# Attention copies on VectorE, the last bias as a one-row product, and a reordered output projection in a four-layer graph network

### What does this kernel compute?

```python
def _L3_gnn_ref(x, w_qkv, w_proj, b_proj, ln_gamma, ln_beta, attn_mask):
    ...
    attn = jnp.einsum('bhnd,bhmd->bhnm', q, k) * scale
    attn = jnp.where(attn_mask[None, None] == 0, -jnp.inf, attn)
    attn = jax.nn.softmax(attn, axis=-1)
    o = jnp.einsum('bhnm,bhmd->bhnd', attn, v).transpose(0, 2, 1, 3).reshape(b, n, d)
    o = o @ w_proj + b_proj
    mu = jnp.mean(o, axis=-1, keepdims=True)
    var = jnp.mean(jnp.square(o - mu), axis=-1, keepdims=True)
    ln = (o - mu) * jax.lax.rsqrt(var + LN_EPS) * ln_gamma + ln_beta
    return o + ln
x = _layernorm(x + _L0_gnn_ref(x, adj, ...), axis=-1)
x = _layernorm(x + _L1_gnn_ref(x, adj, adj, ...), axis=-1)
x = _layernorm(x + _L2_gnn_ref(x, adj, ...), axis=-1)
x = _layernorm(x + _L3_gnn_ref(x, ..., adj), axis=-1)
```

### What does the change do?

DVE copies 10 of the 16 units of an attention layer instead of 5, and ACT 6 instead of 11. In the last layer the projection's bias is no longer added by DVE as it reads the bank: PE puts it into the bank by products of a row of ones with the bias row (high and low part), and ACT copies the bank out with a scale. In both attention layers the output projection waits for each piece of q_hi and of q_lo by itself, and does its products with q_hi ahead of those with q_lo. POOL adds the last shortcut before it computes the inverse root, where it did so after it. ORDER is another interleaving on ACT, DVE, PE and POOL, of which one line is shown here.

```diff
--- before.py
+++ after.py
@@ -60,7 +60,7 @@
 B_SLOTS = 2 * LAYER_SLOTS + 5
 PARTS = 3
 
-DVE_UNITS = (1, 4, 7, 10, 13)
+DVE_UNITS = (0, 1, 3, 5, 6, 8, 9, 11, 13, 14)
 
 
 def copies(n, dve):
@@ -84,33 +84,34 @@
 ORDER = dict(
     tensor="""
-        w*1 0*18 1*6 0*9 1*9 0*4 1*12 0*29 1*4 0*13 1*32 0*8 1*3 0*12 1*3 0*1 1*1 0*2 1*3 0*9 1*9 0*3 1*5 0*3
...
+        w*1 0*6 1*6 0*12 1*12 0*13 1*9 0*29 1*3 0*6 1*1 0*7 1*23 0*8 1*1 0*1 1*14 0*5 1*3 0*6 1*1 0*9 1*8 0*1
...
@@ -144,6 +145,8 @@
         m_half = sb("m_half", [P, RT])
         zero = sb("zero", [P, 1])
         zeros = sb("zeros", [P, P], f16)
+        ones = sb("ones", [1, P], f16)
+        bp_hi, bp_lo = sb("bp_hi", [1, D], f16), sb("bp_lo", [1, D], f16)
 
 
 
@@ -208,8 +211,8 @@
         chunk_loaded = [sem(f"loaded_{ms[0]}") for ms in CHUNKS]
         b0_loaded, rows_loaded, vecs_loaded, w_set, w_hi_s, w_lo_s, id_s, half_s = (
             sem(n) for n in ("b0_loaded", "rows_loaded", "vecs_loaded", "w_set", "w_hi_done", "w_lo_done", "ident_ready", "half_ready"))
-        gru_bias, qk_bias_mask3, mask2_ready, zeros_ready = (
-            sem(n) for n in ("gru_bias_ready", "qk_bias_mask3_ready", "mask2_ready", "zeros_ready"))
+        gru_bias, qk_bias_mask3, mask2_ready, zeros_ready, bp_ready = (
+            sem(n) for n in ("gru_bias_ready", "qk_bias_mask3_ready", "mask2_ready", "zeros_ready", "bproj_row_ready"))
         passed = sem("passed")
 
         def settled(eng):
@@ -273,9 +276,37 @@
             wh, wl = w(m)
             for i in range(2):
                 c = slice((2 * j + i) * P, (2 * j + i + 1) * P)
+                o = bank[j][:, i * D:(i + 1) * D]
                 for k in range(KT):
-                    last = mm3(bank[j][:, i * D:(i + 1) * D], (act[0][:, k, c], act[1][:, k, c]),
+                    last = mm3(o, (act[0][:, k, c], act[1][:, k, c]),
                                (wh[:, k, :], wl[:, k, :]), k == 0, k == KT - 1)
+            return last
+
+        def out_product(pe, T, m, j, act, L):
+
+            wh, wl = w(m)
+
+            def o(i):
+                return T.HIGH[j][:, i * D:(i + 1) * D]
+
+            def c(i):
+                return slice((2 * j + i) * P, (2 * j + i + 1) * P)
+            if L == 1:
+                for i in range(2):
+                    nc.tensor.matmul(o(i), ones[:, :], bp_hi[:, :], start=i == 0, stop=False, skip_group_check=True)
+                    nc.tensor.matmul(o(i), ones[:, :], bp_lo[:, :], start=False, stop=False, skip_group_check=True)
+            for k in range(KT):
+                if j == 0:
+                    pe.wait_ge(T.S["of_hi"], 2 * L + k + 1)
+                for i in range(2):
+                    first = i == 0 and k == 0 and L == 0
+                    nc.tensor.matmul(o(i), act[0][:, k, c(i)], wh[:, k, :], start=first, stop=False, skip_group_check=True)
+                    nc.tensor.matmul(o(i), act[0][:, k, c(i)], wl[:, k, :], start=False, stop=False, skip_group_check=True)
+            for k in range(KT):
+                if j == 0:
+                    pe.wait_ge(T.S["of_lo"], 2 * L + k + 1)
+                for i in range(2):
+                    last = nc.tensor.matmul(o(i), act[1][:, k, c(i)], wh[:, k, :], start=False, stop=k == KT - 1, skip_group_check=True)
             return last
 
         def adj_product(T, t, b, hi, lo):
@@ -500,9 +531,9 @@
                 to_features(T.LOW, T.recN[L], part).then_inc(T.S["of_fill"], 1)
             if c in (OUT0 + 3, OUT0 + 4) and part == 0:
 
-                if c == OUT0 + 3:
-                    pe.wait_ge(T.S["of_lo"], 2 * L + 2)
-                by_node(T.HIGH, wo_, OF, c - OUT0 - 3).then_inc(T.S["o_fill"], 1)
+                if c == OUT0 + 3 and L == 1:
+                    pe.wait_ge(bp_ready, 3)
+                out_product(pe, T, wo_, c - OUT0 - 3, OF, L).then_inc(T.S["o_fill"], 1)
 
         def split_x_hi(act, T, j):
 
@@ -629,6 +660,11 @@
                 act.wait_ge(T.S["s_min"], 2 * (u0 + n) + j + 1)
                 A(T.p_sb[:, n % 3, j, :], T.sp[:, n % 3, j, :], ACT.Exp, bias=T.s_min[:, n % 3, j:j + 1], scale=-1.0,
                   accum_out=row_sum(T, n, j)).then_inc(T.S["p_exp"], 1)
+            if L == 1 and c in (OUT0 + 4, OUT0 + 5) and part == 0:
+
+                j = c - OUT0 - 4
+                act.wait_ge(T.S["o_fill"], 2 + j + 1)
+                A(T.tB[:, 2 * j:2 * j + 2, :].rearrange("p a d -> p (a d)"), T.HIGH[j][:, :], ACT.Copy, scale=1.0 / WS).then_inc(T.S["res_b"], 1)
             if c == OUT0 + 1 and part < KT:
 
                 t = part
@@ -834,14 +870,9 @@
                 j = c - OUT0 - 4
                 if L == 0:
                     dve.wait_ge(T.S["xb"], 2)
-                dve.wait_ge(T.S["o_fill"], 2 * L + j + 1)
-                if L == 0:
+                    dve.wait_ge(T.S["o_fill"], j + 1)
                     V.scalar_tensor_tensor(out=T.tB[:, 2 * j:2 * j + 2, :].rearrange("p a b -> p (a b)"), in0=T.HIGH[j][:, :],
                                            scalar=1.0 / WS, in1=T.xb2[:, 2 * j:2 * j + 2, :].rearrange("p a b -> p (a b)"),
-                                           op0=ALU.mult, op1=ALU.add).then_inc(T.S["res_b"], 1)
-                else:
-                    V.scalar_tensor_tensor(out=T.tB[:, 2 * j:2 * j + 2, :], in0=T.HIGH[j][:, :].rearrange("p (a b) -> p a b", a=2),
-                                           scalar=1.0 / WS, in1=bp_r.unsqueeze(1).to_broadcast([P, 2, D]),
                                            op0=ALU.mult, op1=ALU.add).then_inc(T.S["res_b"], 1)
             if c in (OUT0 + 4, OUT0 + 5) and part == 1:
                 j = c - OUT0 - 4
@@ -932,11 +963,11 @@
                 G.tensor_tensor(T.xbe[:, :, :], T.x3[:, :, :], bet_r.unsqueeze(1).to_broadcast([P, RT, D]), ALU.add).then_inc(T.S["x_add"], 1)
             if k == 2 * LAYER_SLOTS - 2 and part < 2:
                 j = part
-                rstd(pool, T, T.mvB, T.veB, T.rsB, "b_rs", 3, 2, j, EPS, 1.0)
-
                 pool.wait_ge(T.S["x_add"], 1)
+                pool.wait_ge(T.S["res_b"], 2 + j + 1)
                 G.tensor_tensor(T.obe[:, 2 * j:2 * j + 2, :], T.xbe[:, 2 * j:2 * j + 2, :], T.tB[:, 2 * j:2 * j + 2, :],
                                 ALU.add).then_inc(T.S["x_add"], 1)
+                rstd(pool, T, T.mvB, T.veB, T.rsB, "b_rs", 3, 2, j, EPS, 1.0)
             if k == 2 * LAYER_SLOTS + 2 and part < 2:
                 rstd(pool, T, T.mvB, T.veB, T.rsB, "b_rs", 4, 2, part, EPS, 1.0)
 
@@ -1029,15 +1060,22 @@
                     act.wait_ge(w_set, {"w4": 1, "w3": 3, "w5": 4}[m])
                 nc.scalar.activation(W_hi[:, k], raw(m), ACT.Copy, scale=SCALE[m]).then_inc(w_hi_s, 1)
             if k == len(MATS):
+                act.wait_ge(rows_loaded, 16)
+                nc.scalar.activation(bp_hi[:, :], rep[0:1, 2, :], ACT.Copy, scale=WS).then_inc(bp_ready, 1)
+            if k == len(MATS) + 1:
                 act.wait_ge(chunk_loaded[CHUNK_OF["adj"]], 16)
                 nc.scalar.activation(neg_mask[:, 0], raw("adj"), ACT.Copy, bias=1.0, scale=-1.0).then_inc(mask2_ready, 1)
-            if k == len(MATS) + 1:
+            if k == len(MATS) + 2:
                 act.wait_ge(mask2_ready, 1)
                 nc.scalar.activation(neg_mask[:, 0], neg_mask[:, 0], ACT.Copy, scale=MASK_L2 * WS * WS).then_inc(mask2_ready, 1)
 
         def prepare_dve(dve, k):
             if k == 0:
                 V.memset(zeros[:, :], 0.0).then_inc(zeros_ready, 1)
+            elif k == len(MATS) + 1:
+                dve.wait_ge(bp_ready, 2)
+                V.scalar_tensor_tensor(out=bp_lo[:, :], in0=rep[0:1, 2, :], scalar=WS, in1=bp_hi[:, :],
+                                       op0=ALU.mult, op1=ALU.subtract).then_inc(bp_ready, 1)
             else:
                 m = MATS[k - 1]
                 dve.wait_ge(w_hi_s, k)
@@ -1048,6 +1086,7 @@
             if k == 0:
                 G.memset(ident[:, :], 0.0).then_inc(id_s, 1)
                 G.memset(m_half[:, :], -0.5).then_inc(half_s, 1)
+                G.memset(ones[:, :], 1.0).then_inc(bp_ready, 1)
                 G.memset(zero[:, :], 0.0).then_inc(half_s, 1)
                 pool.wait_ge(id_s, 1)
                 G.affine_select(out=ident[:, :], in_=ident[:, :], compare_op=ALU.not_equal, fill=1.0, base=0,
```

More of the change, by code:

```diff
@@ L92 @@
-        1*3 0*5 1*6 0*1 1*2 0*4 1*1 0*2 1*3 0*2 1*2 0*1 1*5 0*7 1*1 0*1 1*1 0*3 1*3 0*14 1*9 0*8 1*3 0*3 1*36
-        0*26 1*26""",
-    scalar="""
[L95 to L101, removed]
@@ L102 @@
-    vector="""
[L103 to L109, removed]
+        w*1 0*6 1*6 0*12 1*12 0*13 1*9 0*29 1*3 0*6 1*1 0*7 1*23 0*8 1*1 0*1 1*14 0*5 1*3 0*6 1*1 0*9 1*8 0*1
@@ new lines @@
+        1*1 0*15 1*5 0*3 1*27 0*9 1*4 0*5 1*2 0*7 1*1 0*11 1*9 0*16 1*11 0*9 1*18 0*11 1*3 0*1 1*7 0*17 1*8 0*3
+        1*1 0*12 1*12 0*3 1*8 0*5 1*3 0*1 1*3 0*3 1*3 0*3 1*3 0*3 1*3 0*3 1*9 0*6 1*3 0*2 1*3 0*3 1*2 0*3 1*6
```

(27 more changed lines are left out.)

### Where does the old version spend its time?

One profiled execution on the slowest core, in us unless ns is written; L12 is line 12 of the kernel. 1 busy time (PEld: TensorE's weight loads), 2 busy tenths in 40 slices (PEclk: granted clock), 3 DMA queues, 4 the chain that ended last, 5 costly groups with the idle time before them and its releaser, 6 DMA issues. The chain is left out here.

```text
span 296.2 us, 5429 instructions; the slowest of 8 cores (291.6 to 296.2 us)
## 1 busy us (share of the span) xinstructions
PE 249.7 (84%) x1812; PEld 159.0 (54%) x1812; DVE 205.6 (69%) x572; ACT 178.3 (60%) x462; POOL 110.4 (37%) x137
## 2 busy tenths in 40 slices
PE   6499999999999999988699977988989987997500
PEld 6379545454644646443556655665666655564400
DVE  1668673736537655967858975897876787689795
ACT  3506393445657553354277999995457999995100
POOL 1346949180645718157201220315020303207381
PEclk9869999999999999999979997999999999999755
DMA  5993000000000000000333420000134340000003
GB/s 129 304 335 138 3 1 0 3 0 0 2 0 0 2 0 0 2 0 0 90 91 89 107 55 1 3 0 2 43 85 106 92 106 2 2 3 0 0 1 142
DMA packets 7371, 14.38 MB, mean 49 GB/s; under 512 B 1968, under 2 KB 2096, under 8 KB 7216
## 3 DMA queue, kind: packets, MB, share of 16 engines
q1 hardware_dynamic: 7344, 14.04, 17.6%
HBM read 6.69 MB, written 1.05 MB: 26 GB/s over the span
## 5 line engine op out<-in xcount | busy, mean ns | idle before, releaser
L630 ACT ACTIVATE p_sb<-sp,s_min 128x256 f32<-128x256 f32 x128 | 64.1, 511 | 6.2 <-DVE s_min L802 6.2
L802 DVE CUSTOM_DVE_ANT_0 sp<-bank,neg_mask 128x256 f32<-128x256 f32 x128 | 48.1, 420 | 20.4 <-issue 17.6
L493 PE MATMUL bank<-ident,p_sb 128*128 128x128 f32 x256 | 40.3, 284 | 6.5 <-ACT pg L583 5.3
L923 POOL TENSOR_TENSOR rows<-rec,zero 128x128 f32<-128x128 f32 x32 | 12.4, 415 | 78.7 <-DVE rec L816 78.7
L493 PEld LDWEIGHTS bank<-ident,p_sb 128*128 128x128 f32 x256 | 29.7, 144 | 15.2 <-issue 7.5
L462 PE MATMUL bank<-ks,qs 96*128 96x256 f16 x128 | 24.8, 281 | 4.4 <-DVE s_min L802 2.7
L255 PE MATMUL bank<-af_hi,W_hi 128*128 128x512 f16 x72 | 27.3, 379 | 0.0
L256 PE MATMUL bank<-af_hi,W_lo 128*128 128x512 f16 x72 | 27.3, 379 | 0.0
L897 POOL TENSOR_TENSOR keep<-tz,hF 128x512 f32<-128x512 f32 x12 | 18.4, 1532 | 22.5 <-ACT tz L556 22.5
L630 ACT ACTIVATION_READ_ACCUMULATOR p_sb<-sp,s_min 128x1 f32 x128 | 26.0, 203 | 0.0
L583 ACT ACTIVATE pg<-bank 128x512 f32<-128x512 f32 x44 | 25.6, 595 | 0.4 <-PE bank L493 0.4
(11 more groups left out here) (132 smaller groups left out, 625.8 us busy)
## 6 DMA issues: line engine op xcount, KB each, us to landing
raw_b<-in_weights SPq DMA_DIRECT2D x1, 2304.0 KB, 17.9
qs<-q_hi SPq DMA_DIRECT2D x32, 64.0 KB, 2.0
ks<-k_hi SPq DMA_DIRECT2D x32, 64.0 KB, 2.0
raw_a<-in_weights SPq DMA_DIRECT2D x3, 512.0 KB, 9.8
rows<-in_x SPq DMA_DIRECT2D x4, 256.0 KB, 6.7
raw_a<-in_weights SPq DMA_DIRECT2D x4, 256.0 KB, 7.9
qs<-q_lo SPq DMA_DIRECT2D x16, 64.0 KB, 2.0
ks<-k_lo SPq DMA_DIRECT2D x16, 64.0 KB, 2.0
```

What stands on the lines that cost most here:

```text
L493: last = nc.tensor.transpose(T.PT[u % 2][:, i * P:(i + 1) * P], T.p_sb[:, u % 3, j, m * P:(m + 1) * P], ident[:, :])
L630: A(T.p_sb[:, n % 3, j, :], T.sp[:, n % 3, j, :], ACT.Exp, bias=T.s_min[:, n % 3, j:j + 1], scale=-1.0, accum_out=row_sum(T, n, j)).then_i ...
L802: V.tensor_tensor_reduce(out=T.sp[:, n % 3, j, :], in0=T.SC[:, j * N:(j + 1) * N], in1=neg_mask[:, L, unit(n)[4], :], scale=1.0 / (WS * WS ...
```

### How long did it take before?

| | before |
|---|---|
| time, median of 3 runs | 299.64 us (297.93 to 300.08) |
| the profiled execution, its own time | 298.23 us |
| its span, slowest core | 296.2 us (cores 291.6 to 296.2) |
| PE busy | 249.7 us, 84% |
| DVE busy | 205.6 us, 69% |
| ACT busy | 178.3 us, 60% |
| POOL busy | 110.4 us, 37% |

### What happened to the run time?

Change in run time: +2.5%.

| | before | after |
|---|---|---|
| time, median | 299.77 us (297.93 to 300.08, 4 runs) | 306.55 us (306.02 to 306.77, 4 runs) |
| ratio | | 1.0253, 95% interval 1.0192 to 1.0313 |
| span, slowest core | 296.2 us | 304.4 us |
| span, fastest core | 291.6 us | 278.5 us |
| mean granted clock, slowest / fastest core | 0.949 / 0.959 | 0.882 / 0.975 |

The account below looks back on a forecast made before the run. ACT was taken to set the pace while both threads are in attention, and one thread's DVE chain behind the last attention; 3.0 + 1.5 = 4.5 us off 299.64 us gave 295.1 us, range 289.5 to 299.5 us.

Parts of the forecast that it names:

- way to the slower side: Where DVE also has norms and splits, it paces and scores come late: 3.4 us and more, 303 us; slower by over 1%: 0.10.
- The copies moved from ACT to DVE: In attention stretches where ACT is full, ACT sheds 6.0 us and half is won: 3.0 us.
- The tail: Behind the last attention, q_hi products run during q_lo's making (1.31 us), one 0.70 us bank read is won: 1.5 us counted.
- POOL's earlier addition: POOL adding the last shortcut before the inverse root; counted as nothing.

### Why was the prediction wrong?

The forecast was 295.1 us, 4.5 us faster; the kernel took 306.55 us, 6.8 us slower. The main cause: the change also reorders how each engine alternates between the two threads (ORDER), and its new interleaving of the first 35 us makes pairs of cores fall to a granted TensorE clock of 0.81 early (at 35 us in the profiled execution). They stay there for some 160 us, most of it in the recurrent stage, where TensorE is busy without a gap. At least one pair was low in each of the five executions whose cores are on record, and the slowest core sets the time. It costs 24.1 us: with the weights set to zero the same instructions took 282.4 us instead of 306.55 us, with no core at 0.81. With only the interleaving ahead of attention put back, and every other edit kept, the kernel took 290.3 us, 3.2% below the kernel before beside it (300.41 us); with that interleaving alone put into the kernel before it took 313.18 us.

Point by point:

- The step that failed: the prediction counted what the edits do in attention and in the tail, and gave the new interleaving no term at all, neither for the recurrent stage nor for the clock. In its place the runs showed 24.1 us lost to the clock and 7.7 us won ahead of the first scores. The forecast took the clock of the trace before for granted. Its way to the slower side, a DVE that becomes the pacing engine with 13.7 us more work, isn't what happened: the stretch from first to last scores became shorter (120.5 to 119.4 us on the slowest core, 117.9 us on one that kept its clock). So the time came out on the slower side by another way than the one that the forecast had weighed.
- The recurrent stage: not predicted. Without the fall to 0.81 the first scores come 7.7 us earlier (140.1 against 147.8 us, weights zero in both). Most of it is the recurrent stage's own interleaving: with the old start in both, cores that kept their clock that far reached the first scores at 143.9 to 146.5 us with the old recurrent interleaving and at 139.4 to 141.1 us with the new one.
- The copies moved from ACT to DVE: forecast 3.0 us. The scores took 4.2 us less without the fall (weights zero), and 3.8 us less with real weights and the old interleaving ahead of attention. Both include the new interleaving in attention; the two weren't run apart, so the size of this term, and that ACT was what held the stage up, are not shown. ACT is still the fullest engine there, busy for 19.54 of 20 us against 19.97 before.
- The tail: forecast 1.5 us, measured 3.8 us (weights zero). What it counted is there: the projection no longer waits for the 1.31 us in which DVE makes q_lo, and the second bank read is off DVE's chain (from the first to the second statistics of the output it was 2.05 us, and is 1.15 us). The term was too small because TensorE's clock was left out. From the start of the q_hi copy to the first statistics it was 5.59 us (274.18 to 279.77), and is 3.07 us (285.87 to 288.94), 2.5 us less: 1.3 us for q_lo, and 1.0 us because the products themselves took 2.75 us and take 1.75 us. Before, TensorE stood idle for 2.49 us waiting for q_lo and then started a product every 0.21 us, at a granted clock of 0.50 (1.2 GHz); now it idles 0.63 us, with the bias products ahead of that, and starts one every 0.11 us at a granted clock of 1.00 (2.4 GHz). POOL's earlier addition, counted as nothing, wasn't run apart. The chain of the kernel before (start, us, what):

```profile
274.18 0.64 ACT q_hi L639
...
276.29 0.37 PE bank L248
276.66 0.21 PE bank L249
...
279.77 0.76 DVE stB L651 x2
...
281.82 0.76 DVE stB L651 x2
```

The timeline of core 6 of the changed kernel shows the same products at the other spacing (start, us, line, names, shapes, idle before):

```profile
260.78 0.28 PE L303 MATMUL bank<-W_hi,q_hi 128*128 128x256 f16 x1 [0.63 <-ACT q_hi L675]
260.89 0.27 PE L304 MATMUL bank<-W_lo,q_hi 128*128 128x256 f16 x1
```

So the gains were larger than forecast, 15.4 us (297.8 - 282.4, weights zero in both) against 4.5 us, and the clock took back more than all of them, 24.1 us (306.55 - 282.4). The net is 8.7 us against the kernel before with zero weights, and 6.8 us against its time with the real weights as measured beside the changed kernel, 299.77 us; the kernel before itself had medians of 298.3 to 300.41 us in three sets of executions.

What in the new start sets off the fall isn't settled. The start is enough: with the new start and the kernel before's recurrent interleaving behind it, the kernel took 307.64 us and pairs fell in four of four executions. A full recurrent stage isn't enough: with the old start and the new recurrent interleaving TensorE was busy 20.00 of 20 us at a clock of 1.00 in each stretch from 40 to 120 us. But the old start alone doesn't protect: in that kernel's profiled execution the fall came at 149 us, at the beginning of attention, and it took 294.83 us, with the cores that kept their clock at 281.6 to 282.0 us. With the old interleaving in both parts and every other edit kept, no core fell in four executions. A stretch of low clock in the start isn't what protects either: with both parts old, cores 6 and 7 were at a clock of 1.00 from the start to 130 us and didn't fall, and with the new start and the old recurrent interleaving core 2 had 0.73 between 5 and 10 us and fell at 20 us.

### What carries over to other kernels?

When a kernel runs on all cores and keeps TensorE full, look at the granted clock of every core in every execution before reading anything into a change of a few per cent: one pair at 0.81 outweighs all that a better schedule gains. A new order of the work is part of a change even if the diff shows it as one line of numbers, and it needs its own experiment, best by cutting the order at a slot. Running both programs with zero weights separates what a schedule is worth from what this clock level takes.

### What did the runs show of the hardware?

Beside full and half clock there is a third level, 0.81. It comes in pairs of cores (0 and 1, 2 and 3, and so on), a different choice in each execution. In the changed kernel, in the kernel before with the new interleaving ahead of attention, and in the changed kernel with the old recurrent interleaving it began at 35, 35 and 20 us and ended at 195, 196 and 179 us, about 160 us each time. TensorE was busy on both sides of the end: in the changed kernel, on core 2, for 2.00 of 2 us from 194 to 196 us at 0.81 and for 3.97 of 4 us from 198 to 202 us at 1.00. It can come back: in the second of these kernels cores 2 to 7 fell again between 220 and 230 us and stayed at 0.81 to the end of attention, which made them 3.0 to 4.8 us longer than cores 0 and 1 (310.6 to 312.2 against 307.4 and 307.6 us). Its price goes by the stage: 26 us between the cores of one kernel where it lay on the recurrent stage, 11 us where it lay on attention.

It depends on the data: zero weights removed it from the changed kernel in both executions. The kernel before isn't free of low pairs: in one set a pair had a mean clock of 0.867 to 0.873 in 2 of 9 executions (302.72 and 303.39 us, median 298.3), in another one or more pairs had 0.904 to 0.925 in all of seven (median 300.41 us), and none was low in eight executions with zero weights. No trace shows where in these executions the clock was low.

The Trainium skill, page "TensorE: Matmul & The Clock Gate", section "Seeing it yourself", describes such a level: a peak-current limiter that takes TensorE to 13/16 of its clock when three or more cores of a die run dense matmuls, and that zero operands don't trip. The granted 0.81 and the zero-weight run agree with it. The same section has the whole die fall, and hold while the load lasts. Here the measurement decides: in one execution of the changed kernel only cores 2 and 3 fell (304.0 and 303.9 us, with cores 0 and 1 of their die at 275.9 and 278.1 us), and the level ended under full load. Nor were dense products on every core enough: in the profiled execution of the kernel before no core fell, with TensorE of core 2 busy for 96.06 of 100 us.
